# The fold of K's two weight matrices placed between the row sums of the pass over x, with the weights' loads moved

**Trace summary.** The page is one execution under the profiler, slowest core; times in us unless marked ns, Lnnn a source line. Parts: engine busy times, 40 slices in busy tenths (PEclk is TensorE's granted clock), DMA queues, the critical chain, the costliest instruction groups (busy, mean ns, idle before and its releaser), DMA issues.

```text
span 1024.1 us, 17778 instructions; the slowest of 8 cores (982.3 to 1024.1 us)
## 1 busy us (share of the span) xinstructions
PE 877.2 (86%) x5871; PEld 539.4 (53%) x5871; DVE 789.7 (77%) x1090; ACT 520.5 (51%) x897; POOL 370.7 (36%) x348
## 2 busy tenths in 40 slices
PE   5955769967999989987999989787998998999984
PEld 1211334645666656655666656455655665666641
DVE  5734139166999979977999987678897997999984
ACT  0000122366666747654766665446565765676650
POOL 2324200201454444444444444343544443433321
PEclk9987889989999999989999998989999998999998
DMA  8999994854799999999999999999999999999951
GB/s 225 280 218 242 175 221 84 163 84 83 138 186 187 180 189 175 198 182 187 196 169 188 184 186 184 180 187 183 193 185 189 186 175 193 189 160 181 169 106 52
DMA packets 36602, 180.10 MB, mean 176 GB/s; under 512 B 7456, under 2 KB 7584, under 8 KB 22048
## 3 DMA queue, kind: packets, MB, share of 16 engines
q0 software_dynamic: 31184, 161.51, 85.5%
q1 hardware_dynamic: 5328, 17.46, 5.9%
HBM read 327.83 MB, written 16.78 MB: 337 GB/s over the span
## 4 chain that ended last, share of the span: by engine, by line
DMA 35%; DVE 22%; issue 19%; PE 15%; ACT 5%; POOL 2%; DVEq 1%; ACTq 0%; SPq 0%; POOLq 0%
DMA xb<-x,idx 19%; DMA ew<-ew,idx 11%; DMA xb<-x 5%; DVE work L965 5%; DVE work L1007 5%; DVE work L950 4%; ACT work L686 4%; PE E_ps L599 3%; DVE work L973 3%; PE K_ps L494 2%; PE Q_ps L494 2%; DVE retT L987 2%; PE V_ps L494 1%; PE K_ps L450 1%; PE O_ps L536 1%
## 5 line engine op out<-in xcount | busy, mean ns | idle before, releaser
L599 PE MATMUL E_ps<-ew,xnT 128*128 128x512 bf16 x1024 | 245.7, 392 | 42.2 <-DMA ew<-ew,idx 41.2
L680 ACT ACTIVATE work<-work 128x1024 f32<-128x1024 f32 x64 | 67.7, 1058 | 240.2 <-DVE work L1007 240.2
L599 PEld LDWEIGHTS E_ps<-ew,xnT 128*128 128x128 bf16 x1024 | 101.2, 100 | 161.1 <-issue 62.7
L965 DVE TENSOR_TENSOR_SCAN work<-mask,work 128x1024 f32<-128x1024 bf16 x64 | 146.8, 2293 | 4.6
L346 POOL DMA_INDIRECT ew<-ew,idx x64 | 90.1, 1408 | 142.7 <-PE E_ps L599 127.0
L360 POOL DMA_INDIRECT out<-yb,idx x64 | 74.0, 1156 | 178.3 <-DVE yb L1037 170.1
L578 PE MATMUL K_ps<-xnT,wck_sb 128*128 128x256 bf16 x1024 | 134.4, 289 | 1.3 <-ACT work L653 1.3
L536 PE MATMUL O_ps<-wo_sb,retT 128*128 128x512 bf16 x512 | 121.5, 380 | 8.6 <-DVE yb L1025 8.4
L578 PE MATMUL Q_ps<-xnT,wcq_sb 128*128 128x256 bf16 x1024 | 128.6, 281 | 0.0
L578 PE MATMUL V_ps<-xnT,wv_sb 128*128 128x256 bf16 x1024 | 123.8, 275 | 0.0
L661 ACT ACTIVATE work<-work,psc 128x256 f32<-128x256 f32 x256 | 116.2, 500 | 12.7 <-ACT work L653 1.1
(11 more groups left out here) (163 smaller groups left out, 1054.8 us busy)
## 6 DMA issues: line engine op xcount, KB each, us to landing
xb<-x SPq DMA_DIRECT2D x32, 512.0 KB, 6.6
ew<-wo POOLq DMA_DIRECT2D x6, 512.0 KB, 6.0
ew<-wkp POOLq DMA_DIRECT2D x2, 1024.0 KB, 15.5
wcq_sb<-wk POOLq DMA_DIRECT2D x4, 512.0 KB, 7.5
ew<-wqp POOLq DMA_DIRECT2D x2, 1024.0 KB
work<-wq POOLq DMA_DIRECT2D x4, 512.0 KB, 30.3
wv_sb<-wv POOLq DMA_DIRECT2D x1, 2048.0 KB, 42.7
ew<-ew,idx POOLq DMA_INDIRECT x128
```

What stands on the lines that cost most here:

```text
L599: i = t.matmul(E_ps[:, :], xnT_of(hc // 4, j, h), ew[q][:, j * 512:(j + 1) * 512], start=(q < 4 and j == 0), stop=(q >= 4 and j == NJ - 1))
L965: at_a = own.inc(v.tensor_tensor_scan(out=w1, data0=mask[:], data1=w1, initial=0.0, op0=ALU.mult, op1=ALU.add))
```

**Starting point.**

| quantity | before |
|---|---|
| median of 3 runs | 1031.15 us |
| the profiled execution: time, span | 1025.99 us, 1024.1 us |
| spans of the eight cores | 982.3 to 1024.1 us |
| busy: PE, DVE, ACT, POOL | 877.2, 789.7, 520.5, 370.7 us |
| first instruction of the main loop (L578) | 194.43 us |

**Reference program.**

```python
xn = layernorm(x)                                # no gain, no bias
key, value, query = xn@Wk.T + bk, xn@Wv.T + bv, xn@Wq.T + bq
kp = tanh(key@Wkp.T + bkp) * phase_scale         # = tanh(xn@(Wkp@Wk).T + ...): the "fold"
qp = tanh(query@Wqp.T + bqp) * phase_scale
mr = cumsum(value*cos(kp)); mi = cumsum(value*sin(kp))       # within chunks of 64 rows
ret = (mr*cos(qp) + mi*sin(qp)) / sqrt(1024)
s = xn + layernorm(ret, g, b)@Wo.T + bo
# experts: mean of each chunk of 128 rows -> 6 hyperplanes -> expert e1, and e2 (one bit flipped)
g = silu(0.5 * (xn@E[e1] + xn@E[e2]))            # per chunk of 128 rows, weights of 64 experts
out = x + s*g
```

**Patch.** The loads of Wkp and Wk go to the head of GpSimd's queue, ahead of the row statistics. After tile 9's row sums TensorE runs `fold(0)`, with one tile's row sums (10 to 17) after every two of its products, then the row sums of tiles 18 to 31; these now use the banks of E and O. The blocks of Wo are issued after the statistics of tiles 20 to 27 and Wqp's halves after those of 28 and 29; the last two blocks of Wo land in xnT's buffers 1 and 2 and no longer in xb's 5 and 6, so seven gathers of x follow at once (five before), with Wv's load ahead of them, not behind. `bias_rows(1)` moves ahead of the column means, the transposes and their evictions from `fold(0)` to `fold(1)`, and on VectorE `wo_acc` with C_G and the second bias row ahead of the five `xn_half`. The fifth eviction into xnT waits until Wo has been read.

```diff
--- before.py
+++ after.py
@@ -238,10 +238,11 @@
 
 
 
+
         wk_sb = W["wcq"]
         wq_sb = work[:].bitcast(BF16)
         wo_f = [ew[k][:, h * 2048:(h + 1) * 2048].bitcast(F32)
-                for k in (2, 3, 6) for h in range(2)] + [xb[k][:] for k in (5, 6)]
+                for k in (2, 3, 6) for h in range(2)] + [xnT[k][:].bitcast(F32) for k in (1, 2)]
         row2 = [retT[w][0:2, :].bitcast(F32) for w in range(2)]
 
         def wkp_sb(j, a, b):
@@ -320,19 +321,20 @@
                 g.dma_start(out=big[:, q * 2048:(q + 1) * 2048], in_=w_h[nm][
                     :, q * 2048:(q + 1) * 2048]).then_inc(landed[q], 16)
 
+            for hh in range(2):
+                half_of_phase("wkp", 4, hh)
+            for q in range(4):
+                quarter(wk_sb, "wk", d_wk, q)
             for c in range(NC):
                 row_stats(c)
-                if 22 <= c < 24:
-                    half_of_phase("wkp", 4, c - 22)
-                if 26 <= c < 30:
-                    quarter(wk_sb, "wk", d_wk, c - 26)
-            g.wait_ge(p_emb, NC)
-            for j in range(NJ):
-                g.dma_start(out=wo_f[j], in_=wo_h[j * 128:(j + 1) * 128, :]).then_inc(d_wo, 16)
-            for hh in range(2):
-                half_of_phase("wqp", 0, hh)
+                if 20 <= c < 28:
+                    g.dma_start(out=wo_f[c - 20], in_=wo_h[(c - 20) * 128:(c - 19) * 128, :]
+                                ).then_inc(d_wo, 16)
+                elif 28 <= c < 30:
+                    half_of_phase("wqp", 0, c - 28)
             for q in range(4):
                 quarter(wq_sb, "wq", d_wq, q)
+            g.dma_start(out=W["wv"][:], in_=w_h["wv"]).then_inc(d_w["wv"], 16)
 
             def gather_x(p):
                 g.indirect_dma_start(
@@ -364,21 +366,18 @@
                     oob_is_err=False).then_inc(d_out[hc % NY], 16)
 
             g.wait_ge(v_idx, 1)
-            for p in range(5):
+            for p in range(NX):
                 gather_x(p)
-            g.dma_start(out=W["wv"][:], in_=w_h["wv"]).then_inc(d_w["wv"], 16)
-            g.wait_ge(p_fold, 16)
+            g.wait_ge(p_row, 2)
             gather_other(0)
             gather_other(1)
             g.wait_ge(v_wo, 16)
             g.wait_ge(v_accb, 1)
-            gather_x(5)
-            gather_other(2)
-            gather_hub(2)
-            gather_x(6)
             g.wait_ge(p_fold, 32)
             gather_hub(0)
             gather_hub(1)
+            gather_hub(2)
+            gather_other(2)
             gather_hub(3)
             for n in range(LAST):
 
@@ -443,17 +442,46 @@
                                  ones_f[0:2, 0:1], start=True, stop=True)
                 i.then_inc(p_bcol, 1)
 
-
-            for c in range(NC):
+            def row_sums(c):
+
                 t.wait_ge(g_rstd, c + 1)
-                for half, bank in ((0, K_ps), (1, Q_ps)):
+                for half, bank in ((0, E_ps), (1, O_ps)):
                     i = t.matmul(bank[0:32, :], zst[:, c * 32:(c + 1) * 32],
                                  xb[c % NX][:, half * 512:half * 512 + 512],
                                  start=(c == 0), stop=(c == NC - 1))
                 i.then_inc(p_emb, 1)
 
+            def fold(w, wp, wn, landed):
+                for m in range(16):
+                    q = 16 * w + m
+                    if q >= 3:
+                        t.wait_ge(a_fold, q - 2)
+                    d0, half = m // 2, m % 2
+                    if m % 4 == 0:
+                        t.wait_ge(landed[m // 4], 16)
+                    for j in range(NJ):
+                        i = t.matmul(fold_bank[q % 3][:, :],
+                                     wn[:, d0 * D + j * 128:d0 * D + (j + 1) * 128],
+                                     wp(j, half * 512, half * 512 + 512),
+                                     start=(j == 0), stop=(j == NJ - 1))
+                    i.then_inc(p_fold, 1)
+                    if w == 0 and m % 2 == 1:
+                        row_sums(10 + m // 2)
+                    if w == 1 and m in (5, 9):
+
+                        t.wait_ge(v_bcol, 1)
+                        transposes((m - 5) // 2)
+                        transposes((m - 5) // 2 + 1)
+
+            for c in range(10):
+                row_sums(c)
+            t.wait_ge(d_w["wkp"], 32)
+            fold(0, wkp_sb, wk_sb, d_wk)
+            for c in range(18, NC):
+                row_sums(c)
+
             t.wait_ge(v_nat, 1)
-            t.matmul(V_ps[0][0:32, 0:1], murs_n, ones_f[:, 0:1], start=True, stop=True)
+            t.matmul(V_ps[1][0:32, 384:385], murs_n, ones_f[:, 0:1], start=True, stop=True)
             t.wait_ge(d_id, 16)
             t.transpose(V_ps[1][0:32, 0:128], mv[:, 0::2], ident[:])
             t.transpose(V_ps[1][0:32, 128:256], zst[:, 0::33], ident[:])
@@ -479,38 +507,18 @@
                              start=True, stop=True)
             i.then_inc(p_perm, 1)
 
-            def fold(w, wp, wn, landed):
-                for m in range(16):
-                    q = 16 * w + m
-                    if q >= 3:
-                        t.wait_ge(a_fold, q - 2)
-                    d0, half = m // 2, m % 2
-                    if m % 4 == 0:
-                        t.wait_ge(landed[m // 4], 16)
-                    if w == 0 and m in (6, 10):
-                        transposes((m - 6) // 2)
-                        transposes((m - 6) // 2 + 1)
-                    for j in range(NJ):
-                        i = t.matmul(fold_bank[q % 3][:, :],
-                                     wn[:, d0 * D + j * 128:d0 * D + (j + 1) * 128],
-                                     wp(j, half * 512, half * 512 + 512),
-                                     start=(j == 0), stop=(j == NJ - 1))
-                    i.then_inc(p_fold, 1)
-
             t.wait_ge(v_hl, 1)
             t.wait_ge(v_idx, 1)
-            t.wait_ge(d_w["wkp"], 32)
             bias_rows(0, wkp_sb)
             bias_cols(0)
-            t.wait_ge(v_bcol, 1)
-            fold(0, wkp_sb, wk_sb, d_wk)
+            t.wait_ge(d_w["wqp"], 32)
+            t.wait_ge(v_row, 2)
+            bias_rows(1, wqp_sb)
 
             t.wait_ge(v_accg, 1)
             for half, bank in ((0, E_ps), (1, O_ps)):
                 t.matmul(bank[:, :], ones_f, yb[:, half * 512:half * 512 + 512],
                          start=True, stop=True).then_inc(p_cm, 1)
-            t.wait_ge(d_w["wqp"], 32)
-            bias_rows(1, wqp_sb)
             fold(1, wqp_sb, wq_sb, d_wq)
             t.wait_ge(a_T, 4)
             bias_cols(1)
@@ -610,6 +618,9 @@
 
                 tt, h, jg = G // 4, (G % 4) // 2, G % 2
                 s.wait_ge(p_T, G + 1)
+                if G == 4:
+                    s.wait_ge(v_wo, 16)
+                    s.wait_ge(v_accb, 1)
                 if tt >= 3:
                     s.wait_ge(p_E, 8 * (tt - 3) + (4 if h == 0 else 8))
                 s.activation(
@@ -625,9 +636,9 @@
                 s.activation(
                     out=W[("wck", "wcq")[w]][:, d0 * D + half * 512:d0 * D + half * 512 + 512],
                     in_=fold_bank[q % 3][:, :], func=AF.Copy).then_inc(a_fold, 1)
-                if q in (5, 9):
-                    evict((q - 5) // 2)
-                    evict((q - 5) // 2 + 1)
+                if q in (21, 25):
+                    evict((q - 21) // 2)
+                    evict((q - 21) // 2 + 1)
 
             for n in range(LAST):
                 tt, st_ = n // 4, n % 4
@@ -724,10 +735,10 @@
                 two, iota = tab[0:32, 0:6], tab[0:32, 28:60]
 
                 v.wait_ge(p_nat, 1)
-                own.inc(v.tensor_copy(out=msum, in_=V_ps[0][0:32, 0:1]))
+                own.inc(v.tensor_copy(out=msum, in_=V_ps[1][0:32, 384:385]))
                 own.inc(v.tensor_copy(out=natT, in_=V_ps[1][0:32, 0:384]))
                 own.wait()
-                for half, bank in ((0, K_ps), (1, Q_ps)):
+                for half, bank in ((0, E_ps), (1, O_ps)):
                     own.tell(v.tensor_scalar(out=emb[:, half * 512:half * 512 + 512],
                                              in0=bank[0:32, :], scalar1=msum, scalar2=None,
                                              op0=ALU.subtract), v_emb, half + 1)
@@ -925,11 +936,11 @@
 
             bias_row_out(0)
             bias_col_out(0)
+            wo_acc(yb[:, 0:D], C_G, v_accg)
+            bias_row_out(1)
             for G in range(5):
                 xn_half(G)
-            wo_acc(yb[:, 0:D], C_G, v_accg)
             wo_acc(gb[:], C_B, v_accb)
-            bias_row_out(1)
             wo_centred()
             bias_col_out(1)
             out_bias()
```

**Estimate beforehand.** The prediction took the preamble as all that changes, with VectorE leading behind the indices: the loop starts near 182 us instead of 194, a gain of 12 us with its 830 us unaltered, giving 1019 us, 8 in 10 between 1006 and 1033.

**After the run.** Run time went up by 1.9%.

The changed kernel takes 1049.51 us (median of 4 runs, 1047.81 to 1050.55) against 1031.52 us of the kernel before beside it (4 runs): the ratio is 1.0192, 95% interval 1.0138 to 1.0246. It is slower by 1.9%. The profiled execution took 1049.18 us, its span is 1047.4 us (1024.1 before, the same core).

What follows compares the result with a forecast made beforehand.

Steps and rivals of the forecast that it cites:

- The row sums end near 106: Preamble, pass over x: with K's fold between them, row sums end near 106 us, 15 us later than before.
- They are not free there: Between the row sums: K's 16 products (28 us) add to 55 us of row sums, 83 us of TensorE with the fold.
- Behind the indices VectorE now leads: Preamble after indices (near 121 us): VectorE's sums (10 us each) and centred copy (12 us) set loop start near 182.
- The way to the other side: Preamble: folds throttle x, row sums end nearer 120 us, gathers land after 150, loop starts near 202; 1039 us.
- The main loop unaltered: Main loop, behind the preamble: its 830 us stay as they were; the change acts in the preamble alone.

**Why the prediction was wrong.**

The forecast was 1019 us, a gain of 12 from a loop that starts at 182 us and not at 194. It started at 218.4, and the kernel takes 1049.5 us, 1.9% more. **The main cause: K's fold was moved to where TensorE has no free time that it could use, in a pass that the same change made to start late. The row sums end at 132.7 us and not at 90.3, and the shorter way from the indices to the loop gives back only 19 of these 42 us, because VectorE was left to work on Wo at its very end.** Of the 42 us the fold is 28: with it alone taken back out of the pass the row sums end at 104.3. The loads of Wo and Wqp ahead of the last tiles are some 9 (104.3 against 95.6), and the loads of Wkp and Wk at the head are 5 (95.6, with these loads alone moved in the kernel before, against 90.3).

The loss did not need the fold to go back. With the loads of Wkp and Wk put behind the fourth tile's statistics the ratio to the kernel before fell from 1.019 to 1.012, with VectorE's second sum of Wo ahead of its xn work to 1.010, and with both, the fold still between the row sums, to 1.001.

Step by step:

- *"The row sums end near 106" failed, by 27 us.* The sum had the fold start near 40 us, end with its eight tiles near 82, and 14 more tiles take 24 us. The middle term was right: 43.2 us (57.1 to 100.3) against 42. The first was off by 17 us, and this is the step that failed most. I let TensorE do the first ten tiles while the weights came in, as if x's stream and the weights' shared the engines and TensorE went along. In the trace VectorE took up the first five tiles of x at 4.5, 14.6, 23.0, 27.7 and 40.8 us; the fifth, issued at 6.2, landed at 40.6, about when the last of the 4 MB of weights had. As VectorE closes a tile's statistics only after it has read the next, the fourth tile's sums waited for the fifth tile, and only from 43.4 us could seven tiles' sums run, 13.7 us. With the weights issued behind the fourth tile's statistics, seven tiles were summed by 26.5 us and the fold began 9.2 us earlier. The Trainium skill ("DMA: Bandwidth & Descriptors", section "Queues, rings and completion order") says that each DMA engine takes turns, packet by packet, between the queues that have work. What the trace shows agrees with such sharing: the tiles came in slowly while the weights were under way, but four of the five landed before all of the weights had passed. The last term was off by 8 us: tiles 18 to 31 took 32.4 us and not 24, with waits of TensorE of 7.4 us in all for x, while Wo and Wqp were loading. With these two loads put behind all tiles those waits were gone and the row sums ended 7.3 us earlier.
- *"They are not free there" was right, and still too kind.* Taking the fold out of the row sums moved their end by 28.4 us, its full length (27.7). I had counted that, but set it against a saving of the same 28 us behind the gather, having read the trace as if all 32 products of both folds followed the gather's landing. Before, six of K's sixteen products ran between 115 and 125.5 us, inside the wait for the gather that ended at 134 and so at no cost; ten, or 17 us, were on the path. TensorE's instructions of the kernel before, the sixth product and what followed it:

```profile
123.61 1.89 PE L494 MATMUL V_ps<-ew,wcq_sb 128*128 128x512 bf16 x8
134.79 0.58 PE L424 MATMUL T_ps<-ident_bf,xnh 128*128 128x128 bf16 x4 [9.29 <-DVE xnh L713]
```

  In the changed kernel the fold put back behind the indices cost 22.0 us there and not 28, since it filled a wait of 7.3 us for VectorE's first weighted sum. By these traces a move that adds 28 and saves 22 loses 6.
- *"Behind the indices VectorE now leads" was right*, and so were its rates (1.285 and 0.747 us apiece): fifth half of xn, 10 us of sum, 12 us of copy, loop. The stretch was forecast as 61 us and took 69: Q's fold started 22 us behind the indices and not 16, since the first sum ended 18.8 us behind them and the column means between it and the fold, which the forecast left out, took 3.8 us at the lower clock. What the forecast did not do is to ask whether that order had to be. VectorE stood idle for 17.2 us, in three pieces, ahead of these 22 us, and with the sum moved ahead of them the loop started 11.4 us sooner after the indices.
- *The way to the other side was named, with a first half that was right in direction.* It had the row sums end nearer 120 and the loop start at 202, for 1039 us; they ended at 132.7, and the loop started at 218. The stream of x was throttled as it said (the transfer engines' share fell to 0.34 and 0.52 between 60 and 100 us), but with Wo and Wqp loaded late TensorE then waited 0.4 us for tiles and the row sums still ended at 125.4: TensorE's own work set the end. Its sequel was wrong: the gathers were not what ended last in the changed kernel (VectorE waited for them for 3.3 us in all). They were when Wo and Wqp were loaded late, where the transposes waited 10.0 us and the ratio was 1.0235.
- *The main loop unaltered: right*, 829.0 against 829.7 us.

Not settled: the 6.4 us that the fold's place costs with the loads as they are is read from two traces, and scatter in the row sums' end is 3 to 4 us; the times, 1.0192 and 1.0158 of before, overlap in their intervals. The parts of the 42 us are differences of single traces too. Nor was the fold's place tried alone in the kernel before, with the weights' loads at a point that serves both.

**What to carry to other kernels.**

Before work is moved into a stretch because an engine shows idle time there, ask who paces that stretch once the moved loads have changed it: here the loads of Wkp and Wk ahead of the tiles left TensorE's idle time in the pass over x almost all in the first 43 us, before the fold's weights had landed (behind it, 0.6 us with these loads alone moved), and the fold's full 28 us were added. Count as saved only what was on the path: six products that ran while a gather was waited for had cost nothing. And when an engine has a wait and, behind it, work that does not depend on what it waits for, the order of its program is the first thing to change: one line moved was worth 10 to 11 us between the indices and the loop, or about 1% of the time, somewhat more than the better place of Wkp's and Wk's loads (0.7 to 0.9%).

**What the runs showed of the hardware.**

- Bulk loads issued beside a stream of tiles delayed its first tiles: with 4 MB of weights issued from 2.2 us on beside x's first seven tiles (3.5 MB), the fifth tile landed at 40.6 us, with the transfer engines' share at 0.90 and 1.01 and 181 and 191 GB/s counted in the first two windows of 20 us. With the weights issued from 16.8 us on, VectorE took up the fifth tile at 14.3 us. In the second window of the kernel before, with x alone under way, the rate was 257 GB/s.
- TensorE's granted clock after a wait: behind the 9.5 us wait for VectorE the two column means took 2.04 and 1.71 us in the chain, and the window from 214 to 219 us shows a granted clock of 0.50, the lower level of 1.2 GHz. With no wait ahead of it the first took 1.12 us. The Trainium skill ("TensorE: Matmul & The Clock Gate", section "What's actually happening") has two levels, 1.2 GHz after idling and 2.4 GHz after activity; the trace agrees. With the wait the two column means took 3.8 us to the start of the loop, and without it 1.8 us, so the wait cost its length and some 2 us more.

```profile
204.00:214.00 10.00, 1.23 (x12) 1.15 (x11) 10.00 (x16) 0.06 (x1) 0.00 (x0) 0.65 0.00 0
214.00:219.00 5.00, 4.30 (x8) 1.87 (x9) 1.76 (x4) 0.00 (x0) 2.96 (x3) 0.50 0.16 25
```
